# The involution's banded weights from whole float32 matmuls instead of three rounded ones

## The chip, the cores and the metric

The kernel runs on one core of one Trainium2 chip. The metric is the device time of one execution in microseconds. A core has TensorE (PE, with its weight loads shown apart as PEld), VectorE (DVE), ScalarE (ACT), GpSimd (POOL) and SyncE (SP, which here only issues DMAs). Each has its own program and they meet at semaphores only.

## The reference

Two layers, each a residual over x of shape (8, 256, 64, 64) in float32. Layer 0 is a 3x3 dynamic filter whose filters are made by a 1x1 convolution, followed by a batch norm over the whole batch. Layer 1, which the change touches, is an involution:

```python
# y: layer 0's output; _gn: group norm, 32 groups
r  = relu(bn(einsum('bchw,oc->bohw', x, w1) + b1))          # 256 -> 128 channels
wm = einsum('bchw,oc->bohw', r, w2) + b2                    # 128 -> 16 groups * 49 taps
xu = unfold(x, 7)                                           # 49 shifted copies of x
out = (wm.reshape(b, 16, 1, 49, h, w) * xu.reshape(b, 16, 16, 49, h, w) + eps).sum(axis=3)
x = x + involution(_gn(x))
```

So each of 16 groups of 16 channels has its own 49 weights at each pixel, and they come from r by a product over 128 channels.

## The kernel before

Three parts run one after the other, with a barrier between the last two. `layer0` is untouched. `layer1_features` reads x and y again, image by image, finds the group norm's numbers, makes r and writes it to HBM (line 682). It also prepared w2: ScalarE rounded it to `w2_hi` (line 728), VectorE made the remainder `w2_lo` (line 829), and two DMAs wrote both to HBM (line 671).

`layer1_involution` goes through 32 units. A unit is two images (t, four pairs of them) and one eighth of the channels (p, two groups of weights). In the reference's terms it makes wm for two images and two groups, and multiplies. An image is cut into patches of 4x6 output pixels, for which 10x12 = 120 input pixels matter. The weights of a patch are laid out as a banded matrix of 120 inputs by 24 outputs. TensorE makes one column of it for all 352 patches of two images at once: for output position k, `w2u` read at a shifted place is a 128x120 matrix of tap weights, and r at that position is 128x352.

A unit has two phases on TensorE:

- **Taps**, for k = 0 to 23 (`taps`, line 1264): for both groups g, three matmuls of 352 columns into one PSUM bank of `aps`. w2 and r are kept as sums of two rounded halves in the format float32r, and three of the four products of halves are added: w_hi r_hi, w_hi r_lo, w_lo r_hi. Two banks per group let position k + 1 be computed while k is copied out: VectorE copies g = 0 with a bias (line 1211) and ScalarE g = 1 (line 1109), and TensorE waits for the copy of k - 2 before it writes k. Between positions stand 22 groups of four transposes (line 1260), which turn normalised x into patches. ScalarE copies each group out (line 1116).
- **Products** (line 1291): 8 chunks (2 images, 4 rows of patches) of 44 small whole float32 matmuls, 120x32 weights by 48 or 32 columns. VectorE adds each chunk into `res` (lines 1199, 1202), with two PSUM banks between.

VectorE and ScalarE also normalise x for the next image within the taps phase: lines 1165 and 1180 on VectorE, 1094 on ScalarE, at the positions that `SECOND_X1`, `SECOND_EDGES`, `SECOND_NORM`, `NEXT_NORM` and `NEXT_X1` give. r stays in SBUF for the eight units of a pair of images. It was rounded there: ScalarE made `r_hi` (line 1101), VectorE `r_lo` in place (line 1187), 24 pieces each, during unit 0 and in units 7, 15 and 23 for the pair that follows.

The order of all this is written out by hand. The program is not unrolled over all units: `units` (line 966 on) writes five bodies, for unit 0, a loop over units 1 to 6, a body for units 7, 15 and 23, an inner loop for 8 to 14, 16 to 22 and 24 to 30 (inside an outer loop over t), and unit 31.

Of the kernel before, what the change touches and what calls it, by code (L numbers as in the profile page):

```python
# [4 lines left out]
F32 = mybir.dt.float32  # L5
F32R = mybir.dt.float32r
# [4 lines left out]
P = 128  # L11
# [33 lines left out]
PAIRS = 8  # L45
# [15 lines left out]
def build(nc, a, y_dram, r_dram, w2_dram, out):  # L61
    with ExitStack() as ctx:
        ab = ctx.enter_context(nc.sbuf_tensor("ab", [P, B, PAIRS, 2], F32))
        yn = ctx.enter_context(nc.sbuf_tensor("yn", [P, PAIRS, 2], F32))
        with nc.sbuf_tensor("ystats", [P, CT, B * CHUNKS, 6], F32) as ystats:
            layer0(nc, a, y_dram, ystats)
            layer1_features(nc, a, y_dram, r_dram, w2_dram, ystats, ab, yn)
# [506 lines left out]
def layer1_features(nc, a, y_dram, r_dram, w2_dram, ystats, ab, yn):  # L574
# [7 lines left out]
    with ExitStack() as ctx:  # L582
# [14 lines left out]
        w2_raw = sb("w2_raw", [P, GROUPS * W2_LEN])  # L597
        w2_hi = sb("w2_hi", [P, GROUPS * W2_LEN], F32R)
        w2_lo = sb("w2_lo", [P, GROUPS * W2_LEN], F32R)
# [22 lines left out]
        vec_in, w2_in = sem("vec_in"), sem("w2_in")  # L622
        xy_in = [sem(f"xy_in{n}") for n in range(PIECES)]
        w2_hi_done, w2_lo_done, w2_out = sem("w2_hi_done"), sem("w2_lo_done"), sem("w2_out")
# [23 lines left out]
        with nc.Block() as block:  # L648

            @block.sync  # L650
            def _(sp):
# [4 lines left out]
                for n in range(B * PIECES):  # L656
# [10 lines left out]
                    if n == PIECES:  # L667
                        sp.dma_start(w2_raw[:, :], a["w2_pad"]).then_inc(w2_in, 16)
                for part, (w, done) in enumerate(((w2_hi, w2_hi_done), (w2_lo, w2_lo_done))):
                    sp.wait_ge(done, 1)  # L670
                    sp.dma_start(w2_dram[:, :, part, :].rearrange("g p n -> p g n"),
                                 w[:, :].bitcast(F32).rearrange("p (g n) -> p g n", g=PAIRS)).then_inc(w2_out, 16)
                sp.wait_ge(w2_out, 32)
# [14 lines left out]
            def _(act):  # L688
# [27 lines left out]
                def batch(b, s):  # L716
# [3 lines left out]
                    for q in range(PIECES):  # L720
# [5 lines left out]
                        if isinstance(b, int) and (b, q) == (1, 0):  # L726
                            act.wait_ge(w2_in, 16)
                            act.activation(w2_hi[:, :], w2_raw[:, :], ACT.Identity).then_inc(w2_hi_done, 1)
# [5 lines left out]
            def _(dve):  # L734
# [86 lines left out]
                def batch(b, s):  # L821
                    if exists(b - 1):
                        norm(b - 1, 1 - s)
                    for q in range(PIECES):
                        if exists(b):
                            add(b, s, q)
                        if isinstance(b, int) and (b, q) == (1, 0):
                            dve.wait_ge(w2_hi_done, 1)
                            dve.tensor_tensor(w2_lo[:, :], w2_raw[:, :], w2_hi[:, :].bitcast(F32),
                                              ALU.subtract).then_inc(w2_lo_done, 1)  # L830
# [44 lines left out]
def layer1_involution(nc, a, y_dram, r_dram, w2_dram, out, ab, yn):  # L875
# [5 lines left out]
    r_v = r_dram.rearrange("(t s) p (k n) -> t p k s n", s=2, k=POS)  # L881
    YROWS = HROWS // 2
    with ExitStack() as ctx:
# [7 lines left out]
        r_hi = sb("r_hi", [P, POS, 2, BLK], F32R)  # L891
        r_lo = sb("r_lo", [P, POS, 2, BLK], F32R)
# [5 lines left out]
        w2u = sb("w2u", [P, 2, 2, W2_LEN], F32R)  # L898
# [6 lines left out]
        r_raw = r_lo[:, :, :, :].bitcast(F32)  # L905
# [15 lines left out]
        r_hi_done, r_lo_done = sem("r_hi_done"), sem("r_lo_done")  # L921
# [16 lines left out]
        AHEAD = 3  # L938
        R_SPLIT = (13, 14, 16, 17, 20)
# [42 lines left out]
        with nc.Block() as block:  # L982

            @block.sync
            def _(sp):
# [23 lines left out]
                def load_w2(p):  # L1009
                    sp.dma_start(w2u[:, :, :, :].bitcast(F32).rearrange("p a g n -> p (a g n)"),  # L1010
                                 w2_dram[p].rearrange("p a n -> p (a n)")).then_inc(w2_in, 16)
                    sp.dma_start(b2u[:, :, :].rearrange("p g k -> p (g k)"), a["b2_band"][p]).then_inc(w2_in, 16)

                def load_r(t, part):
                    for n in range(2):
                        sp.dma_start(r_raw[:, PP * part:PP * part + PP, n, :],
# [67 lines left out]
            def _(act):  # L1084
# [13 lines left out]
                def split(t, k):  # L1098

                    act.wait_ge(r_in[k // PP], t * 32 + 32)  # L1100
                    act.activation(r_hi[:, k, :, :], r_raw[:, k, :, :], ACT.Identity).then_inc(r_hi_done, 1)

                def unit(t, p, after):
                    u = t * PAIRS + p
                    for k in range(POS):
# [14 lines left out]
                        if isinstance(u, int) and u == 0 and k + AHEAD < POS:  # L1120
                            split(0, k + AHEAD)
# [246 lines left out]
```

## Time and profile before

| | |
|---|---|
| median of 3 runs | 4106.99 us (4105.53 to 4117.34) |
| span of the profiled execution | 4127.2 us |
| first instruction of the taps of unit 0 | 2150.1 us |
| busy PE, PEld | 3466.8 us (84%), 2976.8 us (72%) |
| busy DVE, ACT, POOL | 2708.1 us (66%), 1653.8 us (40%), 1211.4 us (29%) |
| mean granted TensorE clock | 0.917 |
| PE MATMUL records | 38192 |

The profiled execution is one of its own, and its time is its span. Busy time is the union of an engine's records. A whole float32 matmul leaves two weight loads and two matmul records, a float32r one and a transpose one of each. Matmuls are pipelined, so the time that one costs is read from start to start of consecutive records, and not from its duration. "issue" as the end of an idle time says that no semaphore and no engine explains it.

### The profile page before, as it was taken

The numbers are of one execution on the slowest core, as the hardware profiler recorded it, in microseconds if no ns is written. First come the engines' busy times: TensorE is split into PE (matmuls) and PEld (weight loads), VectorE is DVE, ScalarE is ACT, GpSimd is POOL, SyncE is SP. The second block draws the span as 40 slices with busy tenths as digits, with TensorE's granted clock in tenths as the row PEclk, the third lists the DMA queues.
The fourth block names the chain that finished last, engine by engine and source line by source line (L and its number), as shares of the span: only waits on it lengthen the run. The fifth ranks groups of instructions, "written<-read, shape, count | busy, mean of one in ns | idle before, by whom it ended". The sixth has DMA issues, their size and how long they took to land. (4 is left out here: it accounts for less than half of the span.)

```text
span 4127.2 us, 100422 instructions
## 1 busy us (share of the span) xinstructions
PE 3466.8 (84%) x38192; PEld 2976.8 (72%) x38192; DVE 2708.1 (66%) x4525; ACT 1653.8 (40%) x2497; POOL 1211.4 (29%) x596
## 2 busy tenths in 40 slices
PE   6999999999999999966657777877877877777877
PEld 5888888888888888853337767766767767776767
DVE  5777777777777777667736556755557655565555
ACT  2121212121121212116646546745646645665645
POOL 3665665656566566640000000000000000000000
PEclk9999999999999999987769899988889888988889
DMA  4020201102020200028852222422224222332222
GB/s 121 19 62 19 62 19 49 32 19 62 19 63 18 59 21 19 21 100 347 331 175 60 73 69 66 120 66 74 63 70 116 63 69 68 100 81 70 67 69 52
DMA packets 135145, 314.56 MB, mean 76 GB/s; under 512 B 27040, under 2 KB 54944, under 8 KB 133536
## 3 DMA queue, kind: packets, MB, share of 16 engines
q1 hardware_dynamic: 115104, 256.94, 22.3%
q10 hardware_dynamic: 18432, 33.56, 2.2%
q0 software_dynamic: 1152, 17.30, 1.0%
q8 instruction: 368, 6.03, 0.7%
q14 instruction: 89, 0.73, 0.1%
HBM read 220.65 MB, written 87.06 MB: 75 GB/s over the span
## 5 line engine op out<-in xcount | busy, mean ns | idle before, releaser
L1274 PE MATMUL aps<-r_hi,w2u 128*120 128x352 f32 x3072 | 949.7, 355 | 216.6 <-issue 133.2
L461 DVE SCALAR_TENSOR_TENSOR prod<-filt,bf,xn 128x512 f32<-128x512 f32 x1024 | 760.9, 749 | 409.9 <-PE filt L523 402.8
L1109 ACT ACTIVATE cols<-aps,b2u 120x352 f32<-120x352 f32 x768 | 686.0, 893 | 806.7 <-PE aps L1274 772.4
L523 PE MATMUL filt<-x_hi,wf_lo 128*128 128x512 f32 x2304 | 908.3, 394 | 0.3 <-issue 0.3
L523 PE MATMUL filt<-x_hi,wf_hi 128*128 128x512 f32 x2304 | 903.6, 392 | 4.1 <-POOL x_lo L219 4.1
L1211 DVE TENSOR_SCALAR cols<-aps,b2u 120x352 f32<-120x352 f32 x768 | 631.4, 837 | 416.0 <-PE aps L1274 411.4
L523 PE MATMUL filt<-x_lo,wf_hi 128*128 128x512 f32 x2304 | 902.7, 392 | 0.0
L1274 PEld LDWEIGHTS aps<-r_hi,w2u 128*120 128x120 f32 x3072 | 566.7, 190 | 255.6 <-issue 173.5
L1072 POOL TENSOR_TENSOR res<-xq,ynu 128x1024 f32<-128x1024 f32 x64 | 122.0, 1906 | 1828.7 <-DMA out<-res 1072.0
L1291 PE MATMUL cps<-cols,xt 120*32 120x48 f32 x22528 | 360.0, 230 | 276.5 <-issue 252.5
L285 ACT ACTIVATE fu_hi<-fused 128x512 fp32r<-128x512 f32 x128 | 81.0, 633 | 1211.4 <-DVE fused L401 1211.4
L1291 PEld LDWEIGHTS cps<-cols,xt 120*32 120x32 f32 x22528 | 327.9, 129 | 312.5 <-issue 287.9
L1274 PE MATMUL aps<-r_lo,w2u 128*120 128x352 f32 x1536 | 512.4, 334 | 0.0
L523 PEld LDWEIGHTS filt<-x_lo,wf_hi 128*128 128x128 f32 x2304 | 433.6, 188 | 98.4
L523 PEld LDWEIGHTS filt<-x_hi,wf_hi 128*128 128x128 f32 x2304 | 433.9, 188 | 97.8 <-issue 4.8
L523 PEld LDWEIGHTS filt<-x_hi,wf_lo 128*128 128x128 f32 x2304 | 434.1, 188 | 91.8
L237 POOL TENSOR_TENSOR sums<-prod 128x1024 f32<-128x1024 f32 x128 | 308.1, 2407 | 469.9 <-DVE prod L461 469.9
L1116 ACT ACTIVATE xt<-tps 120x512 f32<-120x512 f32 x704 | 437.3, 632 | 3.7 <-PE tps L1260 3.4
L1260 PE MATMUL tps<-ident,xnq 128*120 128x128 f32 x2816 | 430.8, 284 | 0.0
L1260 PEld LDWEIGHTS tps<-ident,xnq 128*120 128x120 f32 x2816 | 364.8, 144 | 17.0
L234 POOL TENSOR_TENSOR sums<-prod 128x1024 f32<-128x1024 f32 x128 | 308.2, 2408 | 228.1 <-DVE prod L461 228.1
L1199 DVE SCALAR_TENSOR_TENSOR res<-cps,gsel,res 128x256 f32<-128x256 f32 x256 | 123.5, 482 | 344.3 <-PE cps L1291 344.3
(126 smaller groups left out, 3479.2 us busy)
## 6 DMA issues: line engine op xcount, KB each, us to landing
yq<-y SPq DMA_DIRECT2D x384, 88.0 KB, 2.2
xn<-x SPq DMA_DIRECT2D x32, 1024.0 KB, 12.1
y<-ybuf ACTq DMA_DIRECT2D x128, 256.0 KB, 2.0
ys<-y SPq DMA_DIRECT2D x32, 1024.0 KB, 7.6
xs<-x SPq DMA_DIRECT2D x32, 1024.0 KB, 9.7
out<-res SPq DMA_DIRECT2D x256, 128.0 KB, 2.2
xq<-x SPq DMA_DIRECT2D x128, 176.0 KB, 3.2
xq<-x SPq DMA_DIRECT2D x128, 152.0 KB, 3.1
```

The lines of the kernel that those rows point to most:

```text
L234: pool.tensor_tensor(sums[:, t, 0:2, :], prod[:, t, 0:2, :], prod[:, t, 2:4, :], ALU.add).then_inc(pair_sums, 1)
L237: pool.tensor_tensor(sums[:, t, 2:4, :], prod[:, t, 4:6, :], prod[:, t, 6:8, :], ALU.add).then_inc(pair_sums, 1)
L461: dve.scalar_tensor_tensor(prod[:, t, k, :].rearrange("p (h w) -> p h w", w=W), filt[:, (t * K0 + k) % RING, :].rearrange("p (h w) -> p h ...
L523: last = pe.matmul(dst, w(t), v(t), start=(n == 0), stop=(n == len(terms) - 1))
L1072: pool.tensor_tensor(res[:, s, :, :], xq[:, HALO:HALO + QROWS, :], ynu[:, 0:1, 1:2].to_broadcast([P, QROWS, W]), ALU.add).then_inc(res_beg ...
L1109: act.activation(cols2[:, :, 1, k // BC, k % BC], aps[0:PATCH, k % 2, 1, 0:2 * BLK], ACT.Identity, bias=b2u[:, 1, k:k + 1]).then_inc(a_act, 1)
L1116: act.activation(xt[:, s, 4 * g:4 * g + 4, :].rearrange("p n c -> p (n c)"), tps[0:PATCH, n % 2, :], ACT.Identity).then_inc(t_copied, 1)
L1199: dve.scalar_tensor_tensor(dst, src[:, 1], gsel[:, 1:2], dst, op0=ALU.mult, op1=ALU.add).then_inc(c_first, 1)
L1211: dve.tensor_scalar(cols2[:, :, 0, k // BC, k % BC], aps[0:PATCH, k % 2, 0, 0:2 * BLK], b2u[:, 0, k:k + 1], None, ALU.add).then_inc(a_dve, 1)
L1260: last = pe.transpose(tps[0:PATCH, n % 2, P * m:P * m + P], xnq[:, c, BR * r:BR * r + PR, :].rearrange("p r c -> p (r c)"), ident[:, :])
L1274: last = pe.matmul(aps[0:PATCH, k % 2, g, 0:2 * BLK], w2u[:, part, g, at:at + PATCH], r[:, k, :, :].rearrange("p s n -> p (s n)"), start=( ...
L1291: last = pe.matmul(rows_of(n % 2)[PCH * q:PCH * q + PCH, :, :, BC * m:BC * m + width], xt[:, s, c * NBC + m, PCH * q:PCH * q + PCH], cols2 ...
```

## The change

w2 and r are no longer rounded into halves. r is loaded as float32 (`rf`) and used as it is, w2 is loaded per unit straight from the padded input, and each of the two groups takes one whole float32 matmul where it took three of float32r. With that go the preparation of w2 in `layer1_features` (one load, one ScalarE and one VectorE operation over 2592 columns, two writes to HBM), the 96 operations each of lines 1101 and 1187, and the waits on them. TensorE now waits for r's DMA itself.

```diff
@@ layer1_features: SyncE, ScalarE, VectorE
-                    if n == PIECES:
-                        sp.dma_start(w2_raw[:, :], a["w2_pad"]).then_inc(w2_in, 16)
-                for part, (w, done) in enumerate(((w2_hi, w2_hi_done), (w2_lo, w2_lo_done))):
-                    sp.wait_ge(done, 1)
-                    sp.dma_start(w2_dram[:, :, part, :].rearrange("g p n -> p g n"), ...)
-                            act.activation(w2_hi[:, :], w2_raw[:, :], ACT.Identity).then_inc(w2_hi_done, 1)
-                            dve.tensor_tensor(w2_lo[:, :], w2_raw[:, :], w2_hi[:, :].bitcast(F32),
-                                              ALU.subtract).then_inc(w2_lo_done, 1)
@@ layer1_involution
-        r_hi = sb("r_hi", [P, POS, 2, BLK], F32R)
-        r_lo = sb("r_lo", [P, POS, 2, BLK], F32R)
+        rf = sb("rf", [P, POS, 2, BLK])
-        w2u = sb("w2u", [P, 2, 2, W2_LEN], F32R)
+        w2u = sb("w2u", [P, 2, W2_LEN])
@@ ScalarE and VectorE, unit(): the splits go, here VectorE's
-                        if isinstance(u, int) and u == 0 and k + AHEAD < POS:
-                            split(0, k + AHEAD)
-                        if new_images(after) and k in R_SPLIT:
-                            split(after[0], R_SPLIT.index(k))
@@ TensorE, taps()
-                        terms = ((0, r_hi), (0, r_lo), (1, r_hi))
-                        for n, (part, r) in enumerate(terms):
-
-                            at = W2_AT - PC * (k // BC) - k % BC
-                            last = pe.matmul(aps[0:PATCH, k % 2, g, 0:2 * BLK], w2u[:, part, g, at:at + PATCH],
-                                             r[:, k, :, :].rearrange("p s n -> p (s n)"),
-                                             start=(n == 0), stop=(n == 2))
+                        at = W2_AT - PC * (k // BC) - k % BC
+                        last = pe.matmul(aps[0:PATCH, k % 2, g, 0:2 * BLK], w2u[:, g, at:at + PATCH],
+                                         rf[:, k, :, :].rearrange("p s n -> p (s n)"), start=True, stop=True)
@@ TensorE, unit()
-                        pe.wait_ge(r_lo_done, t * POS + (k + 1))
+                        pe.wait_ge(r_in[k // PP], t * 32 + 32)
```

TensorE's order at one position of the inner loop over p (units 8 to 30), before. `aps` is the bank that takes the weights, `tps` that of the transposes, and REGISTER_ALU rows compute the values that waits compare with:

```order
L58 REGISTER_ALU
L1260 MATMUL tps<-ident,xnq 120x128 [waits t_copied]
L1260 MATMUL tps<-ident,xnq 120x128 x3
L1301 REGISTER_ALU
L1269 REGISTER_ALU [waits r_lo_done]
L1274 MATMUL aps<-r_hi,w2u 120x352 [waits a_dve]
L1274 MATMUL aps<-r_lo,w2u 120x352
L1274 MATMUL aps<-r_hi,w2u 120x352
```

The same place of the changed kernel:

```order
L1204 MATMUL tps<-ident,xnq 120x128 x3
L1213 REGISTER_ALU [waits r_in4]
L1215 MATMUL aps<-rf,w2u 120x352 [waits a_dve]
L1215 MATMUL aps<-rf,w2u 120x352 [waits a_act]
L58 REGISTER_ALU
```

Six matmuls of a position became two, in the same place between the same waits, and one of the register instructions went, since the value awaited no longer changes with k.

VectorE's order at the start of the products in the body of units 7, 15 and 23, before (`res` takes the finished chunk):

```order
L1180 TENSOR_SCALAR xnq<-xq,abu 128x16x7
L1186 REGISTER_ALU
L1187 TENSOR_TENSOR r_lo<-r_lo,r_hi 128x352 [waits r_hi_done]
L1186 REGISTER_ALU
L1187 TENSOR_TENSOR r_lo<-r_lo,r_hi 128x352 [waits r_hi_done]
L1186 REGISTER_ALU
L1187 TENSOR_TENSOR r_lo<-r_lo,r_hi 128x352 [waits r_hi_done]
L1193 ISA
L1195 REGISTER_ALU [waits res_begun]
L1199 SCALAR_TENSOR_TENSOR res<-cps,gsel,res 128x256 [waits c_ready]
```

The same place of the changed kernel:

```order
L1143 TENSOR_SCALAR xnq<-xq,abu 128x16x7
L1150 ISA
L1152 REGISTER_ALU [waits res_begun]
L1156 SCALAR_TENSOR_TENSOR res<-cps,gsel,res 128x256 [waits c_ready]
L1159 SCALAR_TENSOR_TENSOR res<-cps,gsel,res 128x256 [waits c_first]
```

The three splits ahead of the first chunk are gone, and so are those that stood between the chunks. Nothing else changed its place.

## Rows read from the trace of the kernel before

**Rows 1.** The page: busy time by engine, and the chain's shares by engine

```profile
PE 3466.8 (84%) x38192; PEld 2976.8 (72%) x38192; DVE 2708.1 (66%) x4525; ACT 1653.8 (40%) x2497; POOL 1211.4 (29%) x596
...
PE 29%; issue 12%; DVE 5%; ACT 1%; DMA 0%; DVEq 0%; SPq 0%; ACTq 0%
```

**Rows 2.** Stretches: length, busy us of PE, PEld, DVE, ACT, POOL, PEclk, DMA share, GB/s

```profile
1833.00:2106.00 273.00, 164.34 (x435) 95.19 (x436) 189.50 (x357) 159.09 (x299) 11.03 (x8) 0.70 0.81 318
...
2320.00:4100.00 1780.00, 1362.31 (x27129) 1281.85 (x27128) 1060.25 (x2007) 1034.14 (x1519) 110.42 (x58) 0.88 0.30 76
```

**Rows 3.** PE's waits from 2130 us on: us in total, times, longest

```profile
PE cps L1291 <- issue: 252.5, 152, 3.1
...
PE aps L1274 <- DVE cols L1211: 50.6, 46, 3.0
```

**Rows 4.** Six stretches, the taps of units 17 to 22: sum and mean

```profile
sum 223.00, PE 213.86 PEld 203.86 DVE 159.68 ACT 192.07 POOL 11.36; mean PE 35.64 PEld 33.98 DVE 26.61 ACT 32.01 POOL 1.89
```

**Rows 5.** Six stretches, the products of the same units to the next taps

```profile
sum 151.60, PE 69.61 PEld 63.41 DVE 53.49 ACT 17.39 POOL 11.35; mean PE 11.60 PEld 10.57 DVE 8.91 ACT 2.90 POOL 1.89
```

**Rows 6.** Timeline of PE, one position of unit 16: start, us, engine, line

```profile
3148.28 0.60 PE L1260 MATMUL tps<-ident,xnq 128*120 128x128 f32 x4
...
3148.88 0.32 PE L1274 MATMUL aps<-r_lo,w2u 128*120 128x352 f32 x1
...
3149.36 0.32 PE L1274 MATMUL aps<-r_lo,w2u 128*120 128x352 f32 x1
...
3149.68 0.60 PE L1260 MATMUL tps<-ident,xnq 128*120 128x128 f32 x4
```

**Rows 7.** Timeline, positions 7 to 11 of the same unit

```profile
3152.19 0.85 DVE L1211 TENSOR_SCALAR cols<-aps,b2u 120x352 f32<-120x352 f32 x1 [0.57 <-PE aps L1274]
...
3157.19 0.79 DVE L1211 TENSOR_SCALAR cols<-aps,b2u 120x352 f32<-120x352 f32 x1
...
3158.04 0.42 PE L1274 MATMUL aps<-r_hi,w2u 128*120 128x352 f32 x1 [1.29 <-DVE cols L1211]
```

**Rows 8.** Timeline of PEld in the features, float32 matmuls of 512 columns

```profile
2107.63 0.19 PEld L868 LDWEIGHTS rps<-xs,w1s 128*128 128x128 f32 x1 [0.24 <-issue]
...
2118.36 0.19 PEld L868 LDWEIGHTS rps<-xs,w1s 128*128 128x128 f32 x1 [0.24 <-issue]
```

**Rows 9.** Timeline of PE, the products of unit 16, to unit 17

```profile
3176.09 1.71 PE L1291 MATMUL cps<-cols,xt 120*32 120x48 f32 x142 [0.15 <-ACT cols L1109]
3179.74 1.47 PE L1291 MATMUL cps<-cols,xt 120*32 120x48 f32 x122 [1.93 <-issue]
...
3191.19 2.20 PE L1291 MATMUL cps<-cols,xt 120*32 120x32 f32 x127 [2.24 <-issue]
3195.68 1.28 PE L1291 MATMUL cps<-cols,xt 120*32 120x48 f32 x53 [2.30 <-issue]
3201.94 0.65 PE L1274 MATMUL aps<-r_hi,w2u 128*120 128x352 f32 x1 [4.97 <-issue]
```

**Rows 10.** DMA queues of 3176 to 3202 us, then of 3140.1 to 3176 us

```profile
q8 instruction: 7, 0.11, 2.2%
...
q8 instruction: 2, 0.03, 0.4%
```

**Rows 11.** Timeline of PE, the end of unit 1 and the start of unit 2

```profile
2278.78 0.55 PE L1291 MATMUL cps<-cols,xt 120*32 120x48 f32 x17 [1.72 <-issue]
2282.71 0.62 PE L1274 MATMUL aps<-r_hi,w2u 128*120 128x352 f32 x1 [3.37 <-issue]
```

**Rows 12.** Timeline, unit 0: the wait at its positions 3 to 6

```profile
2162.99 1.08 DVE L1165 SCALAR_TENSOR_TENSOR xq<-yq,ynu,xq 128x192 f32<-128x192 f32 x2 [2.37 <-DMA xq<-x]
...
2165.37 0.62 PE L1274 MATMUL aps<-r_hi,w2u 128*120 128x352 f32 x1 [2.96 <-DVE cols L1211]
```

**Rows 13.** VectorE's work on w2 (the tile's records), and PE in unit 15

```profile
L829 DVE TENSOR_TENSOR w_lo<-w_raw,w_hi x1: 2840/2840/2840, 1881.7 to 1881.7; 128x2592 fp32r<-128x2592 f32 x1
...
3126.28 1.12 PE L1291 MATMUL cps<-cols,xt 120*32 120x48 f32 x88 [3.63 <-DVE res L1202]
```

More of the change, by code:

```diff
@@ L571, in _, with layer1_features @@
                 batches(pe, batch)
-def layer1_features(nc, a, y_dram, r_dram, w2_dram, ystats, ab, yn):
+def layer1_features(nc, a, y_dram, r_dram, ystats, ab, yn):
     PIECES = 4
@@ L881, in layer1_involution @@
     r_v = r_dram.rearrange("(t s) p (k n) -> t p k s n", s=2, k=POS)
+    w2_v = a["w2_pad"].rearrange("p (a n) -> a p n", a=PAIRS)
     YROWS = HROWS // 2
@@ L937, in layer1_involution @@
         NEXT_YQ = 16
-        AHEAD = 3
-        R_SPLIT = (13, 14, 16, 17, 20)
         UPPER = -(-(QBR - 1) * NBC // 4)
@@ L1015, in load_r @@
                     for n in range(2):
-                        sp.dma_start(r_raw[:, PP * part:PP * part + PP, n, :],
+                        sp.dma_start(rf[:, PP * part:PP * part + PP, n, :],
                                      r_v[t, :, PP * part:PP * part + PP, n, :]).then_inc(r_in[part], 16)
@@ L1119, in unit @@
                             normalise(u, 1, (SECOND_NORM.index(k),))
-                        if isinstance(u, int) and u == 0 and k + AHEAD < POS:
-                            split(0, k + AHEAD)
-                        if new_images(after) and k in R_SPLIT:
-                            split(after[0], R_SPLIT.index(k))
                     if after:
                         normalise(u + 1, 0)
-                    if new_images(after):
-                        for k in range(len(R_SPLIT), POS):
-                            split(after[0], k)
                 act.wait_ge(pads, 3)
                 normalise(0, 0)
-                for k in range(AHEAD):
-                    split(0, k)
                 units(act, unit)
@@ L1220, in unit @@
                             add_y(u + 1, 0, NEXT_X1.index(k))
-                        if isinstance(u, int) and u == 0 and k + AHEAD < POS:
-                            split(0, k + AHEAD)
-                        if new_images(after) and k in R_SPLIT:
-                            split(after[0], R_SPLIT.index(k))
                     if after:
                         normalise_edges(u + 1, 0, (0, 1, 2))
-                    k = len(R_SPLIT)
-                    for n in range(2 * CG + 1):
-                        if n > 0:
-                            add_products(u, (n - 1) // CG, (n - 1) % CG)
-                        if new_images(after):
-                            upto = POS - 2 * (2 * CG - n)
-                            for k in range(k, upto):
-                                split(after[0], k)
-                            k = upto
+                    for n in range(2 * CG):
+                        add_products(u, n // CG, n % CG)
                 dve.wait_ge(const_in, 48)
@@ L1243, in _ @@
                 normalise_edges(0, 0, (0, 1, 2))
-                for k in range(AHEAD):
-                    split(0, k)
                 units(dve, unit)
```

27 lines of the change are left out of this document (3 added, 24 removed).

## The prediction

> **What bounds the kernel now.** I read the page first. TensorE is busy 84% of the span and leads the chain of waits with 29%, but "issue" follows with 12%, which no semaphore explains [rows 1]. The stretches show where the change acts. The features, 273 us, run at 318 GB/s with all engines part idle. The units fill the rest, at a steady mix of engines [rows 2]. TensorE's waits say that in the units it hardly waits for anybody (50.6 us for VectorE's copies), while "issue" before the products takes 252.5 us [rows 3]. So I took a unit apart. Its taps last 223.00 / 6 = 37.2 us with TensorE busy 35.6 of them [rows 4]: TensorE is the bound. Its products last 151.60 / 6 = 25.3 us up to the next taps with TensorE busy 11.6 and VectorE 8.9 [rows 5]: something else is the bound.
>
> The timeline shows what. The products run in bursts: after the first one every burst is 127 records (122 + 5 in the one that VectorE interrupts) and then stops for "issue". A matmul record has a weight load beside it, so a burst is some 256 instructions. The starts are 3.65 us and more apart, and behind the last record of a unit stands a hole of 4.97 us [rows 9]. The instruction queue fetched 7 packets, 0.11 MB, in the 26 us of the products and only 2 in the 36 us of the taps before them [rows 10]: 16 KB each, 256 instructions of 64 bytes. So TensorE's program arrives block by block, the next block is asked for when the one before is entered, and that takes about 3.8 us. In the taps a block lasts some 19 us and the fetch hides. In the products it lasts 1.5 to 2.2 us and does not. The hole at the end is the loop's jump back.
>
> **The taps.** In the steady part a rounded matmul of 352 columns costs (3149.36 - 3148.88) / 3 = 0.160 us, and a position with four transposes 1.40 us, without a hole [rows 6]: 6 x 0.160 + 0.44. No whole float32 matmul of 352 columns is in the trace, but those of 512 columns in the features are: 25 steps from 2107.63 to 2118.36 us are 0.429 us a record, two records a matmul [rows 8]. By columns that is 0.429 x 352 / 512 = 0.295 us a record. A position then takes 4 x 0.295 = 1.18 us in place of 0.96, so 0.215 us more, 24 x 0.215 = 5.2 us a unit. One matmul in place of three is thus dearer, since it streams its columns four times where three streamed them once each. Bounds: the rounded matmul carries 13 ns beyond its columns at 2.4 GHz (352 / 2.4 = 147 ns), the record of 512 columns only 2.5 ns beyond two streams (1024 / 2.4 = 426.7 ns). Should every stream of the new one carry 13 ns, a position costs 1.28 us, and 0.1 x 768 = 77 us come on top. Below 4 x 0.293 it cannot go. I take 0.295, the nearest row.
>
> What covers it: VectorE is the bound from position 7 to 12. Its copy of position 7 starts at 3152.19, that of 9 only at 3157.19, because edges and an addition stand between, and TensorE waits 1.29 us for it [rows 7]. Five positions' 1.08 us fall into that stretch. One first half (0.1 us) still delays VectorE's next copy, so 1.0 us is covered, and 0.2 at the additions of positions 16 and 20. All waits for VectorE's copies together are 50.6 / 32 = 1.6 us a unit [rows 3], which caps it. So 5.2 - 1.2 = 4.0 us a unit, 31 x 4.0 = 124 us for units 1 to 31. ScalarE, busy 32.0 of 37.2 us, stays hidden [rows 4].
>
> **Unit 0** loses its splits, but its positions 4 to 6 wait for VectorE, and this for the load of x and y, until 2162.99 [rows 12]. The earlier start (the three splits ahead of the first tap, some 2.4 us) drowns there. Behind it 18 positions pay 0.215 each less the 1.2 covered, 2.7 us, against a stretch of 34.9 us which takes 26.1 in a unit without splits. Some 2 us of that is the lower clock after the wait, and the rest, nearly 7 us, goes. With 0.5 us at the wait itself: -4 us.
>
> **Instruction fetch.** A position has 12 TensorE instructions for taps before (six loads, six matmuls) and 8 after, 96 fewer a unit. In the bodies of units 7 to 30, 23 register instructions go as well. That moves the block boundaries. Counting the whole program's instructions and laying it against the bursts, the boundaries fall every 256. In units 8 to 30 (without 15 and 23) the first falls 14 records into the products, five more behind it, 53 records are left at the end [rows 9]. With every body ahead shorter, the first will fall near record 101, so the first burst is 229 records. Four fetches come in place of five, and 93 records are left. One fetch less (3.8 us) against 127 records more that no longer hide in one (at 12 ns and, at the lower clock, 21 ns: 1.9 us) is -1.9 us. Times 21 units: -40 us. In units 1 to 6 the boundary moves from record 50 to 18, so 49 records are left in place of 17. The jump then comes while the next block is on its way. Unit 1, with 17 left, loses 3.37 us at the jump [rows 11], unit 16, with 53 left, 4.97 us [rows 9]. So +0.5 and +1.6 us in five of them: +11 us. Units 7, 15 and 23 lose their splits: TensorE's waits for VectorE, as 3.63 us in unit 15 [rows 13], go. But they become bound by the fetch, 20 us where they took 19: +3 us with their splits in the taps already given back (-3 us), together 0. Unit 0's products: -0.5 us. Sum -30 us, bounds -60 (each count off in my favour) and +20 us (boundaries elsewhere).
>
> The Trainium skill, "Runtime: NRT & Kernel Launch", section "Instruction fetch mechanics", says that an engine's program is refilled in blocks of 16 KiB, 256 instructions, that crossing a block is mostly hidden, and that a taken branch out of the window stalls. Block size and stall agree with the trace, the hidden crossing does not, as the holes of about 2 us inside the products show. By the page fewer instructions would give nothing back. That is the second rival below.
>
> **Features.** VectorE's 2.84 us on w2 [rows 13] stand in the image loop. The loads bound this stage as much as VectorE does, so I take 1.5 of them, between 0 and 5 us (the load of w2 at the stage's 318 GB/s would be 4). The writes to HBM run beside the last image: nothing.
>
> **Sum.** 124 - 4 - 30 - 1.5 = +88.5 us. The profiled execution took 4127.2 us, 20 over the median of 4107.0. Against itself that is 4216, and against the median 4107 + 89 = 4196 us.
>
> **Rivals.**
> - *The boundaries give nothing back*, as by the page, or because my count is off and the fetches stay five. For it: the gain rests on a count over a program of some 18,000 instructions. Against: the count meets the bursts of four bodies within a few records. 4107 + 119 = 4226 us.
> - *The whole matmul is dearer*, 13 ns on every stream. For it: that is what the rounded one shows at 352 columns. Against: [rows 8]. 4196 + 77 = 4273, half of that 4235.
> - *Not slower: every unit loses a whole fetch.* The place is the products. Each unit would have one block fewer to wait for with nothing in exchange (3.8 us), and the jump would be at its cheap form everywhere (-1.6 us in 20 units). 4107 + 119 - 31 x 3.8 - 32 = 4076 us. It decides from the point where the boundaries lie so that the records behind the last one are few in all bodies. Against it: 119 instructions are less than half a block, and the bodies of one loop differ from those of the other.
> - *The taps are covered more*, by 1.6 us and by ScalarE's end of a position: 4107 + 75 = 4182 us. Within the range.
>
> **How the numbers follow.** Forecast 0.60, nothing back 0.17, dearer 0.10, not slower 0.05, covered more 0.08. A measurement tells about 0.3% (12 us) from no change. Slower by more than that: all but the not-slower rival and a tail of mishaps, 0.93. Within 0.3%: 0.04. Faster: 0.03. The range from 4150 to 4245 takes in the forecast with its fetch bounds, the second case and half of the third.
>
> **What would show it.** In the profile after: two matmul groups of 352 columns, 3072 records, 0.295 us from start to start, and a position with transposes at 1.62 us. Taps of units 17 to 22 near 41.2 us. The first burst of their products near 229 records, then 127, and the products with the jump near 23.4 us. Units 1 to 6 at some 26. The waits for VectorE's copies fall below 30 us. I am wrong if a record costs 0.31 us or more, if the bursts keep five holes in units 8 to 30, or if the taps grow by much less than 4 us, which would mean that another engine set their pace.

## The result, and the profile after

The changed kernel took 4231.54 us (median of 3 runs, 4224.51 to 4235.86) against 4106.99 before: ratio 1.0293, 95% interval 1.0273 to 1.0314. It is slower. The forecast was 4196 us and the range ended at 4245. So the sign and the range held, and the size was 35 us too small. The profiled execution took 102.5 us more than that of before, 4229.7 against 4127.2 us.

The page of the changed kernel: span, busy time by engine, the chain's shares, the instruction queue (packets, MB, share), and two of the costliest groups (busy us, mean ns of one | idle before it):

```profile
span 4229.7 us, 96525 instructions
...
PE 3605.2 (85%) x36656; PEld 2757.8 (65%) x36656; DVE 2652.7 (63%) x4428; ACT 1595.2 (38%) x2400; POOL 1211.8 (29%) x596
...
q8 instruction: 346, 5.67, 0.6%
...
PE 33%; issue 11%; DVE 4%; ACT 1%; SPq 0%; DVEq 0%; DMA 0%
...
L1215 PE MATMUL aps<-rf,w2u 128*120 128x352 f32 x3072 | 1067.1, 478 | 180.1 <-issue 133.4
```

TensorE has 1536 records fewer than in [rows 1] and is busy 138 us longer. Two groups of channels at 24 positions of 32 units are 1536 whole matmuls, and each appears as two records with its own weight load, 3072 in all. The group's mean of 478 ns overlaps its neighbours, so the price of a record is read from the starts.

TensorE's waits of the changed kernel from 2120 us on (us in total, times, longest):

```profile
PE cps L1231 <- issue: 250.6, 150, 3.0
PE aps L1215 <- issue: 133.4, 25, 6.1
PE aps L1215 <- DVE cols L1168: 30.4, 33, 2.8
```

Against [rows 3], the stops inside the products are the same to 2 us (252.5 and 250.6). The waits for VectorE's copies fell by 20 us, from 50.6 to 30.4. That is all that the idle time of the taps gave to cover the longer matmuls.

One position of unit 10 in the changed kernel, TensorE (start, us, engine, line):

```profile
2831.27 0.60 PE L1204 MATMUL tps<-ident,xnq 128*120 128x128 f32 x4
2831.71 1.35 PE L1215 MATMUL aps<-rf,w2u 128*120 128x352 f32 x4
2832.89 0.60 PE L1204 MATMUL tps<-ident,xnq 128*120 128x128 f32 x4
```

Four records start within 2832.89 - 2831.71 = 1.18 us, 0.295 us each, and the position takes 1.62 us where it took 1.40 in [rows 6].

The same six pairs of stretches as [rows 4] and [rows 5], the taps of units 17 to 22 and then their products up to the next taps, in the changed kernel:

```profile
sum 250.80, PE 244.65 PEld 165.97 DVE 158.63 ACT 187.98 POOL 11.36; mean PE 40.77 PEld 27.66 DVE 26.44 ACT 31.33 POOL 1.89
...
sum 148.80, PE 66.75 PEld 61.30 DVE 53.56 ACT 17.40 POOL 11.37; mean PE 11.12 PEld 10.22 DVE 8.93 ACT 2.90 POOL 1.89
```

The taps went from 223.0 to 250.8 us, 4.6 a unit in these six. The products went from 151.6 only to 148.8, 0.5 us a unit where the forecast had 1.9. Two neighbouring units of the same loop body show why. The products of unit 9, then of unit 10, in the changed kernel, TensorE:

```profile
2775.41 2.04 PE L1231 MATMUL cps<-cols,xt 120*32 120x48 f32 x176 [0.17 <-ACT cols L1081]
2777.70 0.79 PE L1231 MATMUL cps<-cols,xt 120*32 120x48 f32 x53 [0.25 <-DVE res L1159]
2780.04 1.51 PE L1231 MATMUL cps<-cols,xt 120*32 120x48 f32 x123 [1.55 <-issue]
...
2791.06 1.23 PE L1231 MATMUL cps<-cols,xt 120*32 120x32 f32 x94 [1.98 <-issue]
2797.78 1.52 PE L1215 MATMUL aps<-rf,w2u 128*120 128x352 f32 x2 [5.49 <-issue]
...
2839.69 1.28 PE L1231 MATMUL cps<-cols,xt 120*32 120x48 f32 x101 [0.16 <-ACT cols L1081]
2843.00 2.27 PE L1231 MATMUL cps<-cols,xt 120*32 120x48 f32 x128 [2.03 <-issue]
...
2858.07 1.23 PE L1231 MATMUL cps<-cols,xt 120*32 120x32 f32 x94 [1.98 <-issue]
2864.17 2.11 PE L1215 MATMUL aps<-rf,w2u 128*120 128x352 f32 x3 [4.87 <-issue]
```

Unit 9 has the forecast's bursts: 176 + 53 = 229 in the first one, 94 behind the last stop. It takes 22.4 us to the next taps, where 23.4 were forecast. Unit 10 stops once more, at record 101, and takes 24.5 us. In this execution 14 of the 21 units of that body stop there, all of units 17 to 22 among them. In the mean of units 8 to 29 (without 15 and 23) the units that stop take 24.9 us and the others 22.5, where the kernel before took 25.5.

The packets of the instruction queue show what differs. Queue 8 in the changed kernel, the last 10.4 us before the products of unit 9 (2765 to 2775.4 us), then the first 3.3 us of the products of unit 10 (2839.69 to 2843 us):

```profile
q8 instruction: 1, 0.02, 0.6%
...
q8 instruction: 1, 0.02, 1.8%
```

In unit 9 the block behind record 101 is fetched from 2770.86 us on, 4.6 us before the products begin. In the last 10.4 us before the products of unit 10 (2829.3 to 2839.69 us) queue 8 moves nothing, and the fetch starts at 2840.62 us, 0.9 us behind the first product. (Each of the five stops of unit 10 ends 2.4 us behind the start of a packet of this queue, so these are TensorE's blocks.) So it is in the three profiles of the changed kernel: this fetch starts 1.2 to 6.4 us ahead of the products in the 34 units without the stop, and 0.85 to 1.4 us behind their start in the 29 with it. The block comes late because its fetch begins late. No other queue moves a packet from 7 us ahead of the products to 2 us into them, so other transfers do not hold it up.

The whole difference of the two profiles, taken from the starts of the taps and products of every unit:

| part | before | after | change | forecast |
|---|---|---|---|---|
| taps, units 1 to 31 | 1157.1 | 1287.4 | +130.3 | +124 |
| products with jumps, units 1 to 31 | 743.7 | 725.7 | -18.0 | -29.5 |
| all up to unit 0's products | 2200.3 | 2191.7 | -8.6 | -5.5 |
| unit 0's products | 21.0 | 19.9 | -1.1 | -0.5 |

### The profile page after: what moved, and what is told of

It is laid out like the page before. It is cut to its first block and busy times, and to the rows that moved or that the text cites. A ratio compares the mean times of both kernels' runs of the same rounds, so it can differ in the third digit from the quotient of the medians.

```text
span 4229.7 us, 96525 instructions
## 1 busy us (share of the span) xinstructions
PE 3605.2 (85%) x36656; PEld 2757.8 (65%) x36656; DVE 2652.7 (63%) x4428; ACT 1595.2 (38%) x2400; POOL 1211.8 (29%) x596
## 5 line engine op out<-in xcount | busy, mean ns | idle before, releaser
L1215 PE MATMUL aps<-rf,w2u 128*120 128x352 f32 x3072 | 1067.1, 478 | 180.1 <-issue 133.4
L1081 ACT ACTIVATE cols<-aps,b2u 120x352 f32<-120x352 f32 x768 | 660.3, 860 | 967.1 <-PE aps L1215 966.9
L1168 DVE TENSOR_SCALAR cols<-aps,b2u 120x352 f32<-120x352 f32 x768 | 620.2, 814 | 583.6 <-PE aps L1215 583.6
L1215 PEld LDWEIGHTS aps<-rf,w2u 128*120 128x120 f32 x3072 | 534.0, 190 | 419.0 <-issue 182.7
L1231 PE MATMUL cps<-cols,xt 120*32 120x48 f32 x22528 | 351.0, 229 | 266.5 <-issue 250.6
L1088 ACT ACTIVATE xt<-tps 120x512 f32<-120x512 f32 x704 | 427.6, 619 | 5.5 <-PE tps L1204 5.5
L240 POOL TENSOR_TENSOR sums<-sums 128x1024 f32<-128x1024 f32 x128 | 308.5, 2410 | 10.0
```

The lines of the kernel that those rows point to most:

```text
L240: pool.tensor_tensor(sums[:, t, 0:2, :], sums[:, t, 0:2, :], sums[:, t, 2:4, :], ALU.add).then_inc(pool_sums, 1)
L1081: act.activation(cols2[:, :, 1, k // BC, k % BC], aps[0:PATCH, k % 2, 1, 0:2 * BLK], ACT.Identity, bias=b2u[:, 1, k:k + 1]).then_inc(a_act, 1)
L1088: act.activation(xt[:, s, 4 * g:4 * g + 4, :].rearrange("p n c -> p (n c)"), tps[0:PATCH, n % 2, :], ACT.Identity).then_inc(t_copied, 1)
L1168: dve.tensor_scalar(cols2[:, :, 0, k // BC, k % BC], aps[0:PATCH, k % 2, 0, 0:2 * BLK], b2u[:, 0, k:k + 1], None, ALU.add).then_inc(a_dve, 1)
L1215: last = pe.matmul(aps[0:PATCH, k % 2, g, 0:2 * BLK], w2u[:, g, at:at + PATCH], rf[:, k, :, :].rearrange("p s n -> p (s n)"), start=True, ...
L1231: last = pe.matmul(rows_of(n % 2)[PCH * q:PCH * q + PCH, :, :, BC * m:BC * m + width], xt[:, s, c * NBC + m, PCH * q:PCH * q + PCH], cols2 ...
```

## The experiments

All times below are medians in us, and each ratio is against the kernel before on the same chip. The kernel before had medians of 4127.16, 4112.89 and 4120.53 in the three sets, so a difference between kernels of different sets carries some 10 us of doubt.

**b_again** is the kernel before, profiled a second time.

> The kernel before, unchanged, for a second profile of it. The changed kernel's profile is 102.5 us longer than the one of before, but the medians lie 124.5 us apart. Theory A: the profile of before was 20 us above its own median by chance, so a second one shows a span near 4105 us, and the 20 us lie in the products (their fetches), not in the taps. Rival: profiling itself costs this kernel 20 us, then the span is near 4127 us again.

It took 4123.1 us, span 4121.3. Both expectations missed: it did not fall to 4105 us, and profiling does not cost 20 us either, since the median of the kernel before in this set, 4127.16, lies above this profile. What moved is the level of the whole set. Taps of units 1 to 31: 1155.8 us, products 741.7, within 2 us of the first profile. The later profile of before, b_third below, has 1153.0 and 735.1, so one kernel's stages differ by up to 4 us in the taps and 9 in the products.

**three_no_split** takes the splits away and keeps three rounded matmuls. r is rounded where it is made and loaded once, r's remainder is left out, and its place in the sum is filled by r again.

```
-                        terms = ((0, r_hi), (0, r_lo), (1, r_hi))
-                        for n, (part, r) in enumerate(terms):
+                        for n, part in enumerate((0, 0, 1)):
... (rf loaded as a rounded tile, all splits and their waits gone)
```

> Only the splits of r in the involution go; the taps keep three rounded matmuls per group (on a rounded r twice, so the remainder of r is left out of the sum), w2 is prepared as before. Theory A (the splits were nearly hidden): unit 0 gains about 8 us and units 7, 15, 23 together 3 to 6, so 4107 - 12 = 4095 us. Rival: the splits are worth 30 us or more, then the whole matmuls cost more than 130 us and the result only hides it.

It took 4091.9, ratio 0.991 (0.9893 to 0.9926), 35 us less than before. The time itself came near the expected 4095, but the difference did not: 12 us were expected. It is the rival's 30 us or more, yet not by the rival's cause, as the stages show. Its six pairs of stretches (taps, then products):

```profile
sum 225.20, PE 216.19 PEld 206.09 DVE 160.09 ACT 192.13 POOL 11.36; mean PE 36.03 PEld 34.35 DVE 26.68 ACT 32.02 POOL 1.89
...
sum 144.70, PE 74.46 PEld 68.02 DVE 53.51 ACT 17.27 POOL 11.35; mean PE 12.41 PEld 11.34 DVE 8.92 ACT 2.88 POOL 1.89
```

Taps of units 1 to 31 take 1156.1 us, as before. The products take 720.1, 22 us less, because the register instructions that went with the splits' waits moved the boundaries: the first burst is 165 records and 30 are left behind the last stop. The two spans differ by 26.9 us (4121.3 and 4094.4), so some 5 us, nearly all ahead of the products of unit 0, are what the splits themselves cost.

**whole_kept** has the whole matmuls alone. Splits and remainders are still made but the whole matmul reads only the rounded parts.

```
-                        for n, (part, r) in enumerate(terms):
-                            last = pe.matmul(aps[...], w2u[:, part, g, at:at + PATCH], r[:, k, :, :]..., ...)
+                        last = pe.matmul(aps[...], w2u[:, 0, g, at:at + PATCH].bitcast(F32),
+                                         r_hi[:, k, :, :].bitcast(F32)..., start=True, stop=True)
```

> The kernel before with one edit: one whole float32 matmul per group in place of the three rounded ones. All splits and the preparation of w2 stay (the halves are read as float32, the remainders are left out of the sum). Theory A (taps +4.2 us a unit, block boundaries of TensorE's program decide the products): the taps add 124 + 6 = 130 us; each unit has 96 instructions fewer and none of the 23 register ones is gone, so in units 8 to 30 the boundary falls 78 records into the products and well after the block was asked for: first bursts of 206 records, products of 22.8 us with the jump in place of 25.2, -50 us. 4185 us, so faster than the changed kernel although it does more work. Rival (boundaries give nothing back): 4107 + 130 + 10 = 4247 us, slower than the changed kernel.

4198.2, ratio 1.0166 (1.0149 to 1.0183). It makes the splits besides the whole matmuls, and is faster than the changed kernel, as expected. Against its own set it is 71 us slower than before, where 78 were expected (4185 against 4107). The rival, 4247 us, fell. Stretches (taps, then products):

```profile
sum 252.00, PE 245.82 PEld 166.54 DVE 158.51 ACT 187.87 POOL 11.37; mean PE 40.97 PEld 27.76 DVE 26.42 ACT 31.31 POOL 1.89
...
sum 130.20, PE 61.12 PEld 55.97 DVE 52.84 ACT 17.41 POOL 11.36; mean PE 10.19 PEld 9.33 DVE 8.81 ACT 2.90 POOL 1.89
```

The taps are those of the changed kernel (252.0 and 250.8): the matmuls alone make them longer, and the splits cost them nothing. The products are 3.1 us a unit shorter than the changed kernel's. The timeline of unit 11 shows what differs:

```profile
2916.68 2.03 PE L1287 MATMUL cps<-cols,xt 120*32 120x48 f32 x176 [0.16 <-ACT cols L1109]
2918.96 0.54 PE L1287 MATMUL cps<-cols,xt 120*32 120x48 f32 x30 [0.26 <-DVE res L1202]
...
2931.47 1.43 PE L1287 MATMUL cps<-cols,xt 120*32 120x48 f32 x117 [1.99 <-issue]
2937.37 2.70 PE L1271 MATMUL aps<-r_hi,w2u 128*120 128x352 f32 x4 [4.48 <-issue]
```

The boundary lies 23 records earlier than in the changed kernel (78 in place of 101), the first burst is 206 records, and no unit stops at the first boundary.

**after_pad60 and after_pad188** are the changed kernel with transposes of the identity ahead of unit 0, run once, that only move the boundaries (two instructions each).

```
                 pe.wait_ge(const_in, 48)
+                for _ in range(30):        # 94 in after_pad188
+                    pe.transpose(tps[0:P, 0, 0:P], ident[:, :], ident[:, :])
```

> The changed kernel with 30 transposes (60 instructions) on TensorE ahead of unit 0, run once while it waits for the first loads. Nothing else changes but where the blocks of 256 instructions begin. Theory A: in units 8 to 30 the boundary moves from record 101 to 71 of the products and the block behind it is asked for 30 records' worth of instructions earlier, before the products begin. Of 21 such units 14 stop there now; none will: first bursts of 199 records, products with the jump near 22.7 us in place of 24.2, so 4231 - 30 = 4200 us. Rival (the place of the boundaries does not matter, the stops come from the DMA rings being busy): 4231 us.

> As the kernel with 30 transposes ahead of unit 0, but 94 of them (188 instructions), the opposite phase. Theory A: in units 8 to 30 the boundary falls 7 records into the products, five more behind it, 60 records left: first bursts of 135 records, products with the jump near 25.4 us as in the kernel before, +1.2 us a unit against the changed kernel. Units 1 to 5: 12 records left and the cheap jump, -1.3 us each. Together some +18 us against the changed kernel and +65 us against the one with 30 transposes. Rival (any extra instructions ahead of unit 0 help, say by what TensorE does before the first load lands): as fast as with 30.

after_pad60 took 4184.3, ratio 1.0137 (1.012 to 1.0154). after_pad188 took 4270.8, ratio 1.0379 (1.035 to 1.0408). The same program is thus 1.4% or 3.8% slower than before, 86 us apart, by what stands ahead of its loops. The first came 16 us below what was expected, the second lost 44 us against the changed kernel in the same set where 18 were expected. Both rivals fell: the place of the boundaries matters, and extra instructions do not help as such. Most of the difference lies in the products. Against after_again the taps of units 1 to 31 of after_pad188 take 9 us more (1297.1 against 1288.0), its products 35 us more (749.5 against 714.7). In after_pad60 the taps take 1289.1 and the products 673.9. after_pad60, its stretches (taps, then products):

```profile
sum 251.60, PE 245.61 PEld 166.32 DVE 158.37 ACT 187.46 POOL 11.35; mean PE 40.93 PEld 27.72 DVE 26.39 ACT 31.24 POOL 1.89
...
sum 131.40, PE 60.20 PEld 54.79 DVE 52.47 ACT 17.23 POOL 11.35; mean PE 10.03 PEld 9.13 DVE 8.74 ACT 2.87 POOL 1.89
```

after_pad188, the products alone:

```profile
sum 157.00, PE 72.38 PEld 66.45 DVE 53.53 ACT 17.30 POOL 11.36; mean PE 12.06 PEld 11.07 DVE 8.92 ACT 2.88 POOL 1.89
```

after_pad188, the products of one unit of the inner body in the timeline, from the first product to the next taps:

```profile
2980.03 1.63 PE L1231 MATMUL cps<-cols,xt 120*32 120x48 f32 x135 [0.16 <-ACT cols L1081]
...
2998.03 1.44 PE L1231 MATMUL cps<-cols,xt 120*32 120x48 f32 x60 [0.77 <-issue]
3004.92 1.52 PE L1215 MATMUL aps<-rf,w2u 128*120 128x352 f32 x2 [5.44 <-issue]
```

Five stops and a jump of 5.4 us make 24.9 us. after_pad60 has four stops, 124 records behind the last, and a hole of 3.6 us at the jump in the unit shown (4.5 in the mean of the body):

```profile
2894.40 0.46 PE L1231 MATMUL cps<-cols,xt 120*32 120x48 f32 x23 [0.26 <-DVE res L1159]
...
2907.60 2.67 PE L1231 MATMUL cps<-cols,xt 120*32 120x48 f32 x124 [1.86 <-issue]
2913.89 2.70 PE L1215 MATMUL aps<-rf,w2u 128*120 128x352 f32 x4 [3.62 <-issue]
```

**after_again** is the changed kernel, timed again beside after_pad188.

> The changed kernel, unchanged, beside the same runs of the kernel before as the other kernels here. Theory A: the profiles said +102.5 us, the medians +124.5, since the profile of before (and a second one, 4121.3 us) lies 15 to 20 us over the median it was compared with. Against its own runs of before the changed kernel is then 2.5% slower, ratio 1.025. Rival: 1.029 as first measured, and the profiles understate the loss.

4226.8, ratio 1.0273 (1.0242 to 1.0304), between the two expectations (1.025 and 1.029). In its profile 8 of the 21 units stop at record 101, where the first had 14, and its products sum to 714.7 us in place of 725.7. So how many units stop there varies between executions.

**before_pad142** moves the boundaries of the kernel before in the same way, with 71 transposes.

> The kernel before with 71 transposes (142 instructions) on TensorE ahead of unit 0. Theory A: the phase that helps in the changed kernel helps here too. In units 8 to 30 the boundary falls 71 records into the products, first bursts of 199, the products with the jump fall from 25.4 to 22.3 us: -60 us. Units 1 to 5 go to a first burst of 107 records and the dear jump, +1.3 us each, units 7, 15 and 23 +1 us each. 4127 - 50 = 4077 us, ratio 0.988. Rival (VectorE's additions take the products over once the fetches are out of the way): -20 us at most.

4053.6, ratio 0.9849 (0.9822 to 0.9877), a little better than the 0.988 expected. Its products in units 17 to 22:

```profile
sum 131.60, PE 58.48 PEld 53.20 DVE 52.77 ACT 17.36 POOL 11.36; mean PE 9.75 PEld 8.87 DVE 8.80 ACT 2.89 POOL 1.89
```

That is after_pad60's 131.4 with the same first burst, 199 records. All the phases of the code that were run, units 8 to 29 without 15 and 23:

| first burst | left behind the last stop | stops | products with jump, us | kernel |
|---|---|---|---|---|
| 199 | 124 | 4 | 21.7, 22.1 | before_pad142, after_pad60 |
| 206 | 117 | 4 | 21.7 | whole_kept |
| 229 | 94 | 4, 5 where 101 stops | 24.2, 23.5, 23.4 | the changed kernel, three profiles |
| 165 | 30 | 5 | 24.0 | three_no_split |
| 142 | 53 | 5 | 25.5, 25.4, 25.0 | before, three profiles |
| 135 | 60 | 5 | 25.7 | after_pad188 |

The form of the weights' matmuls does not matter in this table, the place of the boundaries does. It is worth 4 us a unit. A part of it may be the clock: the mean granted clock of these products was 0.81 to 0.84 in the first two rows of the table and 0.72 to 0.78 in the others. In after_pad60 alone, with the boundaries in one place, products at 0.59 took 23.0 us and at 0.90 21.4 us. By that a difference of 0.08 is some 0.4 us, an estimate from these two stretches. The changed kernel has it the other way round (24.2 us at 0.66, 25.2 us at 0.84), so the clock is at most a small part. The taps had a granted clock of 0.945 to 0.953 in all kernels of the table, so the clock does not explain what the change costs there.

**before_unroll** writes out the loops over p, on all engines.

```
-                    with engine.Fori(1, PAIRS - 1) as p:
+                    for p in range(1, PAIRS - 1):
... (the second loop likewise)
```

> The kernel before with the two inner loops over p written out on every engine: the same work in the same order, without 23 jumps back. Theory A: each jump holds TensorE for 4 to 6 us behind the products, where units that fall through (6, 7, 15, 23, 30) need 19 to 20 us in place of 25.4. 23 x 5.3 = 122 us less, 4127 - 122 = 4005 us, ratio 0.970. The first position of the taps may also start at the higher clock. Rival (the hole behind the products is a wait for w2 or for the copies that the records name badly): no change.

3966.4, ratio 0.9635 (0.9604 to 0.9667), better than the 0.970 expected and faster than both kernels. Against b_third the products of units 1 to 31 take 135 us less, where 122 were expected, and the taps 15 us less (1138.0 against 1153.0), at a granted clock of 0.97 where it was 0.95. Its stretches (taps, then products):

```profile
sum 220.80, PE 210.76 PEld 200.46 DVE 165.27 ACT 191.45 POOL 11.35; mean PE 35.13 PEld 33.41 DVE 27.54 ACT 31.91 POOL 1.89
...
sum 120.20, PE 63.03 PEld 57.40 DVE 48.08 ACT 17.29 POOL 11.35; mean PE 10.51 PEld 9.57 DVE 8.01 ACT 2.88 POOL 1.89
```

The products take 20.0 us in place of 25.3, and the timeline has no hole between them and the next taps:

```profile
2834.20 1.54 PE L1291 MATMUL cps<-cols,xt 120*32 120x48 f32 x128 [2.57 <-issue]
2839.00 0.25 PE L1291 MATMUL cps<-cols,xt 120*32 120x32 f32 x2 [3.26 <-issue]
2839.24 0.39 PE L1274 MATMUL aps<-r_hi,w2u 128*120 128x352 f32 x1
```

The loop over t still jumps back behind units 14 and 22, and there a hole remains, of 5.7 and 4.6 us. The rival, which had no change, fell. The stops inside the products stay. The Trainium skill, "Runtime: NRT & Kernel Launch", "Instruction fetch mechanics", says that a taken branch out of the window of loaded blocks stalls the engine, and that this speaks for unrolling. By that rule the hole behind the products goes with the jumps, and the trace agrees. It also says that crossing a block is mostly hidden. The 250.6 us of stops in the products of the changed kernel do not agree with that.

**b_third, after_third and after_unroll** ran on one chip: one execution of each kernel, and the changed kernel with the same loops written out.

> The kernel before, unchanged, for a profile on the same chip as the next run. The medians of before in three sets of runs were 4107.0, 4127.2 and 4112.9 us, so its level moves by 0.5% from chip to chip and hour to hour. Theory A: the taps of units 1 to 31 are stable (1157.1 and 1155.8 us so far), the products carry the differences (743.7 and 741.7).

> The changed kernel on the same chip. Theory A: taps of units 1 to 31 1288 us, 131 us over before; products 715 to 726 us, 15 to 30 under it, by how many of the units 8 to 30 stop at record 101; spans 100 to 115 us apart. Rival: on one chip the spans lie 125 us apart, and then the products give nothing back.

> The changed kernel with the inner loops over p written out, as was done to the kernel before (which went to 0.9635 of itself). Theory A: the taps' cost does not depend on the loops and the fetches hit both alike once the phases are mixed: 3966 + 31 x 4.2 - 5 = 4091 us, 0.995 of before. Rival (the changed kernel's shorter program profits from being fetched in the loops, or loses there): off by 20 us or more from that.

The two took 4110.7 and 4216.3 us, spans 4108.9 and 4214.5, +105.6, within the 100 to 115 expected. Of it the taps are +135.2, the products -26.1, all up to unit 0's products -2.5 and unit 0's products -0.9. Stretches of b_third (taps, then products):

```profile
sum 224.70, PE 215.60 PEld 205.48 DVE 159.81 ACT 191.99 POOL 11.36; mean PE 35.93 PEld 34.25 DVE 26.64 ACT 32.00 POOL 1.89
...
sum 148.40, PE 66.87 PEld 60.70 DVE 53.30 ACT 17.30 POOL 11.35; mean PE 11.14 PEld 10.12 DVE 8.88 ACT 2.88 POOL 1.89
```

and of after_third:

```profile
sum 249.90, PE 243.75 PEld 165.35 DVE 158.61 ACT 187.68 POOL 11.36; mean PE 40.62 PEld 27.56 DVE 26.43 ACT 31.28 POOL 1.89
...
sum 142.70, PE 62.70 PEld 57.42 DVE 53.10 ACT 17.24 POOL 11.36; mean PE 10.45 PEld 9.57 DVE 8.85 ACT 2.87 POOL 1.89
```

after_unroll took 4091.1, ratio 0.9935 (0.9912 to 0.9957), where 0.995 was expected. Its stretches (taps, then products):

```profile
sum 245.20, PE 239.17 PEld 161.94 DVE 163.09 ACT 186.85 POOL 11.35; mean PE 39.86 PEld 26.99 DVE 27.18 ACT 31.14 POOL 1.89
...
sum 118.00, PE 61.05 PEld 55.43 DVE 49.27 ACT 17.34 POOL 11.35; mean PE 10.18 PEld 9.24 DVE 8.21 ACT 2.89 POOL 1.89
```

Between the two unrolled kernels the spans differ by 119.1 us: +132.7 in the taps, -2.1 in the products. Without the jumps of the inner loops, and with boundaries that wander from unit to unit, the fetch gives next to nothing back. The other 11.5 us that the change saves lie up to the products of unit 0 and in them.

**one_pass** is three_no_split with one rounded matmul for each group of channels, so that both remainders are left out. It asks how much of the taps TensorE sets.

```
-                        for n, part in enumerate((0, 0, 1)):
+                        for n, part in enumerate((0,)):
```

> As the kernel without splits and with three rounded matmuls, but one rounded matmul per group (the products with both remainders are left out). Theory A: TensorE needs 0.32 + 0.44 us for a position and is no longer the bound of the taps; ScalarE is, busy 32.0 us of a unit's taps in the kernel before, so they fall from 37.3 to about 33 us and not by the 15 us that the matmuls lose. 4092 - 31 x 4.3 = 3960 us, ratio 0.960. Rival (TensorE was never the bound, the copies set the pace): under 1 us a unit.

3766.6, ratio 0.9149 (0.9126 to 0.9171). This missed by almost 200 us. Its stretches (taps, then products):

```profile
sum 185.30, PE 157.46 PEld 118.83 DVE 154.56 ACT 178.57 POOL 11.35; mean PE 26.24 PEld 19.80 DVE 25.76 ACT 29.76 POOL 1.89
...
sum 104.40, PE 57.54 PEld 53.10 DVE 52.58 ACT 17.12 POOL 11.35; mean PE 9.59 PEld 8.85 DVE 8.76 ACT 2.85 POOL 1.89
```

The taps take 30.9 us with ScalarE busy 29.8 of them, so ScalarE is their next bound. They shrink by 6 us where I had 4.3. The rest of the miss is in the products. Unit 9 of this kernel, TensorE:

```profile
2662.02 2.03 PE L1251 MATMUL cps<-cols,xt 120*32 120x48 f32 x176 [0.15 <-ACT cols L1099]
2664.62 2.05 PE L1251 MATMUL cps<-cols,xt 120*32 120x48 f32 x176 [0.57 <-DVE res L1177]
2666.88 2.05 PE L1251 MATMUL cps<-cols,xt 120*32 120x48 f32 x176 [0.20 <-DVE res L1177]
2669.13 2.05 PE L1251 MATMUL cps<-cols,xt 120*32 120x48 f32 x176 [0.20 <-DVE res L1177]
2675.89 0.94 PE L1234 MATMUL aps<-rf,w2u 128*120 128x352 f32 x2 [4.71 <-issue]
```

All 704 records run in 9.2 us, with no stop for "issue", and then comes the jump. Nine units (9, 11, 13, 17, 19, 21, 25, 27 and 29) are like this. The other units of the body keep their stops. They pass from the products to the taps without a hole, except for 14 and 22, behind which the loop over t jumps back (5.0 us each). The whole program fetched 261 packets, against 346 in the changed kernel. Its loop body has 1741 TensorE instructions in the trace, 7 blocks, and that seems to be short enough that its blocks are partly still loaded when it comes round. That is argued from the pattern, and was not tested by changing the length alone. The changed kernel's body, of 1837 instructions, never ran so.

## Why the prediction was right, and where it was not

- **The bound.** TensorE set the taps and the instruction fetch the products, before and after. whole_kept isolates the first (only the matmuls changed, taps +4.4 us a unit), the paddings the second.
- **The price of a record, 0.295 us, and the position, 1.62 us:** as forecast. The rival of the dearer matmul fell.
- **The cover, 1.2 us a unit: too large.** It is 5.2 less the 4.2 measured, 1.0 us, and with 135.2 / 31 = 4.4 in the pair on one chip 0.8. The waits for VectorE's copies, which the forecast let cover 1.2 us a unit, fell by only 20 us in 32 units [rows 3], 0.6 a unit. What covers the rest was not isolated. The forecast that they would fall below 30 us was just missed, at 30.4.
- **Unit 0 and the features, -5.5:** -8.6 in the first pair and -2.5 in the pair on one chip, on either side.
- **The fetch: the places were right, the gain was not.** The boundaries fell where the count put them (18 in units 1 to 6, 101 in the inner body, 94 records left). The step that failed is "the first burst is 229 records" taken for all 21 units. It needs the block behind record 101 to have arrived, and in 14 units it had not. These kept five stops, which the prediction itself had named as a sign of being wrong. A size was off as well, the other way: a unit without the stop saves about 3.0 us (25.5 to 22.5) and not 1.9, one with it 0.6. So the 21 units gave back 1.3 us each and not 1.9, and the products -18 us and not -30. In the other two profiles, with 8 and 7 stopping units, it was -27 and -26. That these lie near the forecast is partly luck, two errors against each other. The fetch of the block began late where the engine stopped, but what makes it begin late stays open. I only know that with the boundary at record 71 (after_pad60) or 78 (whole_kept) no unit stops.
- **The step behind it** took this gain for a property of the change. The phase of the code alone moves the changed kernel between 4184 and 4271 us, and in the unrolled pair the gain in the products is 2 us. The first rival ("the boundaries give nothing back", 4226 us) came nearest in time, but its mechanism fell: the boundaries do give and take. The unrolled pair shows what it would be without them, +119 us. That rival's sum was +119 as well, but from other terms: the taps cost 132.7 us where it had 124, and the part up to unit 0's taps and products gave back 11.5 where it had 5.5.
- **The level.** Between the medians the change was worth 124.5 us where the forecast had 88.5, 36 us more. Of these, 14 are in the terms above (102.5 against 88.5). The other 22 are the level: the profiled execution of before lay 20 us over the first median, that of after 2 us under its own. Other sets of before had medians 6 to 20 us higher than 4106.99, and the change was worth +114 us beside after_again and +96 us beside after_third, where the first medians had +124.5. I had said this gap and then built on the lower number.
- **Not slower** (a whole fetch lost in every unit): did not happen. Of the kernels with whole matmuls only after_unroll, another program, goes below before.

## What to carry to other kernels

Compare forms of a matmul by the time from start to start in the trace: one whole float32 matmul of 352 columns (two records of 0.295 us, 1.18 us for both groups) was dearer than three rounded ones (0.160 us each, 0.96 us), and an edit that drops matmuls can still make TensorE longer. Where the timeline shows bursts of equal length with "issue" between them, ask whether the program's own arrival is the bound, as it was here. The place of the block boundaries moved the time by up to 2% with the work unchanged, so a change of 1 or 2% is to be measured at two phases, or with the loops written out, before it is put down to the edit. And look there for gain: 71 idle transposes gave 1.5%, writing out two loops 3.7%.

## What the hardware showed that I had not expected

- A boundary near the start of a dense stretch may or may not stop the engine, in neighbouring units of one execution: at record 101 in 14, 8 and 7 of 21 units. With the stop the block's fetch began 0.85 to 1.4 us behind the first product, without it at least 1.2 us ahead.
- The jump costs least at both ends, in the mean of the units of a body: 3.9 to 4.4 us with 15 to 30 records behind the last boundary, 5.1 to 5.8 with 49 to 79, 4.5 to 5.2 with 88 and 94, 4.4 to 4.5 with 117 and 124. The 3.4 us of [rows 11] and the 4.97 of [rows 9] are the lowest of their bodies (3.9 and 5.65 in the mean), so the prediction's difference of 1.6 us between them came out near the means' 1.8. Why the jump varies so was not tested.
- The shortest loop body skipped part of its fetches (one_pass, 704 products in 9.2 us, where the changed kernel needs 16.9 in unit 9).
